# Time mix with four exponents from one difference and chunk-major products, and a last attention batch without a second pass over its context

### What is the reference?

```python
def _wkv(time_decay, time_first, k, v):
    w = -jnp.exp(time_decay)
    def step(carry, kv_t):
        aa, bb, pp = carry
        kk, vv = kv_t
        ww = time_first + kk
        p = jnp.maximum(pp, ww)
        e1 = jnp.exp(pp - p)
        e2 = jnp.exp(ww - p)
        out = (e1 * aa + e2 * vv) / (e1 * bb + e2)
        ww2 = pp + w
        p2 = jnp.maximum(ww2, kk)
        e1b = jnp.exp(ww2 - p2)
        e2b = jnp.exp(kk - p2)
        return ((e1b * aa + e2b * vv, e1b * bb + e2b, p2), out)
# time mix: x0 = layernorm(x); xn = layernorm of x0 with ln1_g, ln1_b; xk, xv, xr mix xn with xn shifted by one
# k, v, r = xk @ Wk.T, xv @ Wv.T, xr @ Wr.T;  x0 = x0 + (sigmoid(r) * wkv(k, v)) @ Wo.T
# cross attention, per batch and head: softmax((q k^T + q rel_k) * scale) (v + rel_v), 16 heads of 32
```

### What was edited?

Cross attention: each of the 32 chunks is visited once. The last batch projects keys and values in turn like the others, with the turns and weighings of batch 6 between them at four slots a pair; of its last six value units two run in its own period and four in the closing period, and only behind those come its turns and weighings, with no projection between them. Time mix: TensorE goes chunk by chunk over all four output groups and starts on a chunk when it is mixed (and, on the way back, when it is gated). VectorE makes one difference d = k - top(before) per group; ScalarE makes each of the four exponents as a Relu of d with sign and bias, then exp(-x); the four subtractions on VectorE and GpSimd go. The numerator is gated on GpSimd while the reciprocal runs, and the product with the reciprocal comes behind the sums of the next group.

```diff
--- before.py
+++ after.py
@@ -902,7 +902,7 @@
 T_GROUPS = 2 * KT_TILES + 2
 P_GROUPS = KT_TILES + 1
 S_JOBS = [(c, o) for c in range(NCH) for o in range(OCT)]
-VISITS = [(b, c, "kv") for b in range(B - 1) for c in range(NCH)] + [(B - 1, c, kind) for kind in "kv" for c in range(NCH)]
+VISITS = [(b, c) for b in range(B) for c in range(NCH)]
 
 
 def keys_of_chunk(c):
@@ -920,16 +920,28 @@
     return range(0, TPC + 1) if c == 0 else range(TPC * c + 1, TPC * (c + 1) + 1)
 
 
+def key_units(q):
+
+    b, c = VISITS[q]
+    return [("k", q, b, c, g) for g in range(KC)]
+
+
+def value_units(q):
+
+    b, c = VISITS[q]
+    return [("v", q, b, c, kt) for kt in tiles_of_chunk(c)]
+
+
 def units_of_visit(q):
-
-    b, c, kinds = VISITS[q]
-    ks = [("k", q, b, c, g) for g in range(KC)] if "k" in kinds else []
-    vs = [("v", q, b, c, kt) for kt in tiles_of_chunk(c)] if "v" in kinds else []
-    return vs + ks if q == 0 else ks + vs
-
-
-VISITS_OF = [range(p * NCH, (p + 1) * NCH) for p in range(B + 1)]
-UNITS = [[u for q in VISITS_OF[p] for u in units_of_visit(q)] for p in range(B + 1)]
+    return value_units(q) + key_units(q) if q == 0 else key_units(q) + value_units(q)
+
+
+UNITS = [[u for c in range(NCH) for u in units_of_visit(b * NCH + c)] for b in range(B - 1)]
+LAST = (B - 1) * NCH
+HELD = [u for q in (LAST + 2, LAST + 3) for u in value_units(q)]
+BEFORE_END = 2
+UNITS += [units_of_visit(LAST) + units_of_visit(LAST + 1) + key_units(LAST + 2) + key_units(LAST + 3) + HELD[:BEFORE_END],
+          HELD[BEFORE_END:]]
 ORDER = [u for units in UNITS for u in units]
 NUMBER = {u: n for n, u in enumerate(ORDER)}
 
@@ -937,7 +949,7 @@
 def on_dve(unit):
 
     kind, q, b, c, j = unit
-    return kind == "k" and (c == 0 or (b == B - 1 and c == 1))
+    return kind == "k" and c == 0
 
 
 def counted(of):
@@ -947,28 +959,27 @@
 
 K_NTH, V_NTH = counted(lambda u: u[0] == "k"), counted(lambda u: u[0] == "v")
 K_DVE_NTH, K_ACT_NTH = counted(on_dve), counted(lambda u: u[0] == "k" and not on_dve(u))
-LAST_OF_VISIT = [units_of_visit(q) for q in range(len(VISITS))]
 
 
 PAIR_SLOTS = (18, 23, 28, 33, 38, 43, 48)
+LAST_PAIR_SLOTS = (17, 21, 25, 29, 33, 37, 41)
 
 
 def period(p):
 
     slots = 2 * len(UNITS[p])
-    at = [[] for _ in range(slots + 8)]
-    put = lambda slot, item: at[min(slot, slots + 7)].append(item)
+    at = [[] for _ in range(slots + 20)]
+    put = lambda slot, item: at[slot].append(item)
     order = "ptrs"
-    if p == B - 1:
-        turns, weighs = (lambda j: 16 + j // 2), (lambda kt: turns(2 * kt + 1) + 1)
-        scored, spread = (21, 22, 24, 25, 27, 28, slots, slots), 31
-    elif p == B:
-        turns, weighs = (lambda j: 12 + j // 2), (lambda kt: max(turns(2 * kt + 1) + 1, 2 * kt + 4))
-        scored, spread = (), slots + 4
+    if p == B:
+        turns, weighs = (lambda j: slots + j // 2), (lambda kt: slots + kt + 2)
+        scored, spread = (), slots + 17
     else:
         order = "trps"
-        turns = lambda j: (13, 14, 15, 16)[j] if j < 4 else PAIR_SLOTS[j // 4 - 1] + j % 4
-        weighs, scored, spread = (lambda kt: PAIR_SLOTS[kt // 2]), (23, 28, 33, 38, 43, 48, 54, 56), 52
+        pairs = LAST_PAIR_SLOTS if p == B - 1 else PAIR_SLOTS
+        turns = lambda j: (13, 14, 15, 16)[j] if j < 4 else pairs[j // 4 - 1] + j % 4
+        weighs = lambda kt: pairs[kt // 2]
+        scored, spread = ((21, 25, 29, 33, 39, 41, 47, 49), 45) if p == B - 1 else ((23, 28, 33, 38, 43, 48, 54, 56), 52)
     if p >= 1:
         for kt in range(P_GROUPS):
             put(weighs(kt), ("p", kt))
...
@@ -1137,9 +1148,9 @@
             for p, ba, items in PERIODS:
                 for c in range(NCH):
                     q = p * NCH + c
-                    if 2 <= q:
+                    if 2 <= q < len(VISITS):
                         load_ctx(sp, q)
-                    if ba >= 0 and c == {B - 1: 3, B: 2}.get(p, 1):
+                    if ba >= 0 and c == 1:
                         exchange_near(sp, ba)
                     if c == 3 and p + 1 < B:
                         load_corr(sp, p + 1)
@@ -1604,16 +1615,16 @@
     p3, p4 = padded("pow_past"), padded("pow_now")
     over_xn = Region(nc, s.xn_at)
     p1, p2 = over_xn.tensor("pow_out_past", [P, KC, B, SQ]), over_xn.tensor("pow_out_now", [P, KC, B, SQ])
-    wneg, p_now = m.tensor("wneg", [P, KC]), m.tensor("p_now", [P, 2, B, SQ])
+    wneg, wpos, nfirst = (m.tensor(n, [P, KC]) for n in ("wneg", "wpos", "nfirst"))
+    den = m.tensor("den", [P, 2, B, SQ])
     assert m.at <= s.fwk_at, m.at - s.fwk_at
 
     sum_v, sum_1 = kp, fade
-    num, out_now = diff, xa
-    den = p_now
+    step_of_k, num, out_now = diff, diff, xa
 
     tr = Turned(nc, sem, s, "b9_", vec, "ln1_g", "ln1_b")
-    names = ("mixed k_ps v_ps r_ps k_in v_in gate_in pads dve_step decay_exp top_done a_dve a_pool "
-             "exps num_pool out_done gated y_ps x_done").split()
+    names = ("mixed k_ps v_ps r_ps k_in v_in gate_in pads dve_step decay_exp biases top_done rectified "
+             "exps num_pool num_done num_gated gated y_ps x_done").split()
     S = {n: sem("b9_" + n) for n in names}
     bank = s.bank
     row = lambda ap: ap.rearrange("p b q -> p (b q)")
@@ -1623,34 +1634,47 @@
         def _(pe):
             tr.tensor(pe, nm)
             for i, (x, wn, done) in enumerate(((xk, "awk", "k_ps"), (xv, "awv", "v_ps"), (xr, "awr", "r_ps"))):
-                pe.wait_ge(S["mixed"], KC * (i + 1))
                 pe.wait_ge(s.loaded[wn], 16)
-                for o in range(KC):
-
-                    pe.wait_ge(tr.ready, KC)
-                    if i == 2:
-                        pe.wait_ge(S["k_in"], o + 1)
-                    linear_to_features(nc, bank(4 * ((i + 1) % 2) + o), w[wn], o, x[:].rearrange("p c b q -> p c (b q)")).then_inc(S[done], 1)
+                pe.wait_ge(tr.ready, KC)
+                if i == 2:
+                    pe.wait_ge(S["k_in"], KC)
+                for c in range(KC):
+                    pe.wait_ge(S["mixed"], KC * i + c + 1)
+                    for o in range(KC):
+                        last = nc.tensor.matmul(bank(4 * ((i + 1) % 2) + o), w[wn][:, c, o * P:(o + 1) * P],
+                                                x[:, c].rearrange("p b q -> p (b q)"), start=(c == 0), stop=(c == KC - 1))
+                        if c == KC - 1:
+                            last.then_inc(S[done], 1)
             pe.wait_ge(s.loaded["awo"], 16)
-            pe.wait_ge(S["gated"], KC)
-            for t in range(NT):
-                pe.wait_ge(S["v_in"], KC)
-                linear_to_tokens(nc, bank(t), gate[:].rearrange("p c b q -> p c (b q)"), t, w["awo"], 0, D).then_inc(S["y_ps"], 1)
+            pe.wait_ge(S["v_in"], KC)
+            for c in range(KC):
+                pe.wait_ge(S["gated"], c + 1)
+                for t in range(NT):
+                    last = nc.tensor.matmul(bank(t), gate[:, c].rearrange("p b q -> p (b q)")[:, t * P:(t + 1) * P], w["awo"][:, c, :],
+                                            start=(c == 0), stop=(c == KC - 1))
+                    if c == KC - 1:
+                        last.then_inc(S["y_ps"], 1)
 
         @block.scalar
         def _(act):
             act.wait_ge(s.loaded["vecs"], 16)
-            nc.scalar.activation(wneg[:], vec("decay"), ACT.Exp).then_inc(S["decay_exp"], 1)
+            nc.scalar.activation(wpos[:], vec("decay"), ACT.Exp).then_inc(S["decay_exp"], 1)
             tr.scalar(act, xa)
             split = lambda b: b.rearrange("p (b q) -> p b q", b=B)
             for o in range(KC):
                 act.wait_ge(S["k_ps"], o + 1)
                 nc.scalar.copy(kp[:, o, :, 1:], split(bank(4 + o))).then_inc(S["k_in"], 1)
+            act.wait_ge(S["biases"], 1)
             for o in range(KC):
-                act.wait_ge(S["a_dve"], 2 * o + 2)
-                act.wait_ge(S["a_pool"], 2 * o + 2)
-                for x in (p3[:, o, :, 1:], p4[:, o, :, 1:], p1[:, o], p2[:, o]):
-                    nc.scalar.activation(x, x, ACT.Exp).then_inc(S["exps"], 1)
+                act.wait_ge(S["top_done"], 2 * o + 2)
+                col = lambda x: x[:, o:o + 1]
+                powers = ((p3[:, o, :, 1:], 1.0, col(wpos)), (p4[:, o, :, 1:], -1.0, col(wneg)),
+                          (p1[:, o], 1.0, col(vec("first"))), (p2[:, o], -1.0, col(nfirst)))
+                for x, sign, bias in powers:
+                    nc.scalar.activation(x, step_of_k[:, o], ACT.Relu, scale=sign, bias=bias).then_inc(S["rectified"], 1)
+                for k, (x, _, _) in enumerate(powers):
+                    act.wait_ge(S["rectified"], 4 * o + k + 1)
+                    nc.scalar.activation(x, x, ACT.Exp, scale=-1.0).then_inc(S["exps"], 1)
                 act.wait_ge(S["v_ps"], o + 1)
                 nc.scalar.copy(vp[:, o, :, 1:], split(bank(o))).then_inc(S["v_in"], 1)
             for o in range(KC):
@@ -1663,10 +1687,6 @@
             for x, v in ((kp, PAST), (vp, 0.0), (p3, 0.0), (p4, 0.0)):
```

(37 more changed lines are left out.)

### What did one profiled run look like?

One profiled execution on the slowest core, in us unless ns is written; L12 is line 12 of the kernel. 1 busy time (PEld: TensorE's weight loads), 2 busy tenths in 40 slices (PEclk: granted clock), 3 DMA queues, 4 the chain that ended last, 5 costly groups with the idle time before them and its releaser, 6 DMA issues. The chain is left out here.

```text
span 1645.4 us, 26522 instructions
## 1 busy us (share of the span) xinstructions
PE 1447.2 (88%) x11120; PEld 1058.0 (64%) x11120; DVE 748.9 (46%) x1280; ACT 486.1 (30%) x804; POOL 556.5 (34%) x312
## 2 busy tenths in 40 slices
PE   7778987377988989999999999999998897827995
PEld 3556865243544778888888887888886574413873
DVE  2455279989535342332323323223232314995833
ACT  0323312141112214243252432434333251402612
POOL 6101048756424042232231331322323333534911
PEclk9778966688997999999999999999999999868997
DMA  6300030010101421011011110111111116003000
GB/s 239 147 8 1 0 141 1 0 71 1 77 0 58 142 67 59 30 52 52 31 58 35 52 54 31 54 53 38 51 43 59 44 59 263 0 1 122 1 0 26
DMA packets 50101, 91.29 MB, mean 55 GB/s; under 512 B 28600, under 2 KB 41664, under 8 KB 46912
## 3 DMA queue, kind: packets, MB, share of 16 engines
q1 hardware_dynamic: 49984, 89.60, 15.4%
HBM read 79.89 MB, written 9.70 MB: 54 GB/s over the span
## 5 line engine op out<-in xcount | busy, mean ns | idle before, releaser
L1162 POOL TENSOR_TENSOR ctx_hi<-ctx_raw,one 128x1536 fp32r<-128x1536 f32 (+1 forms) x36 | 102.9, 2858 | 602.1 <-DMA ctx_raw<-in_ctx 409.3
L1344 ACT COPY ET<-PS 128x512 f32<-128x512 f32 (+1 forms) x224 | 129.8, 586 | 292.8 <-PE PS L1258 224.3
L1447 DVE TENSOR_SCALAR_CACHE_REDUCE E<-PS 128x384 f32<-128x384 f32 (+1 forms) x256 | 131.8, 571 | 177.4 <-PE PS L1235 176.8
L1416 DVE TENSOR_TENSOR V<-PS,vbias 128x512 f32<-128x512 f32 (+1 forms) x104 | 71.8, 691 | 218.7 <-PE PS L1202 218.6
L1258 PE MATMUL PS<-ident,E 128*128 128x128 f32 (+1 forms) x832 | 124.7, 275 | 9.1 <-ACT ET L1344 8.8
L1165 POOL TENSOR_TENSOR ctx_raw_r<-ctx_raw,ctx_hi 128x1536 fp32r<-128x1536 f32 (+1 forms) x36 | 131.3, 3648 | 2.8
L1202 PE MATMUL PS<-wv_lo,ctx_hi 128*128 128x512 f32 (+1 forms) x416 | 127.8, 407 | 0.0
L1202 PE MATMUL PS<-ctx_raw_r,wk_hi 128*128 128x384 f32 (+1 forms) x512 | 127.3, 354 | 0.0
L1351 ACT ACTIVATE E<-E,peak 128x1601 f32<-128x1601 f32 x64 | 103.5, 1623 | 68.4 <-DVE peak L1452 68.4
L1202 PE MATMUL PS<-ctx_hi,wk_hi 128*128 128x384 f32 (+1 forms) x512 | 120.6, 357 | 2.3 <-POOL ctx_raw_r L1165 2.3
L1202 PE MATMUL PS<-wv_hi,ctx_hi 128*128 128x512 f32 (+1 forms) x416 | 120.7, 412 | 0.8 <-issue 0.8
(11 more groups left out here) (282 smaller groups left out, 2350.1 us busy)
## 6 DMA issues: line engine op xcount, KB each, us to landing
ctx_raw<-in_ctx SPq DMA_DIRECT2D x27, 768.0 KB, 4.4
ctx_raw<-in_ctx_first SPq DMA_DIRECT2D x9, 900.0 KB, 4.5
rel_scr<-rel_out SPq DMA_DIRECT2D x8, 640.0 KB, 3.6
fwk<-in_fwk SPq DMA_DIRECT2D x1, 4096.0 KB, 25.4
fwv<-in_fwv SPq DMA_DIRECT2D x1, 4096.0 KB, 12.4
corr<-rel_scr SPq DMA_DIRECT2D x64, 48.0 KB
p_scr<-E SPq DMA_DIRECT2D x16, 192.0 KB, 2.3
near<-p_scr SPq DMA_DIRECT2D x64, 48.0 KB
```

Of the source, the lines that this page charges most:

```text
L1162: nc.gpsimd.tensor_tensor(ctx_hi[r][:, :, 0:n], ctx_raw[r][:, :, 0:n], one[:].unsqueeze(1).broadcast_to([P, KC, n]), ALU.mult).then_inc(S[ ...
L1344: nc.scalar.copy(ET[0:n, j % ET_RING, :], src[0:n, :]).then_inc(S["et_out"], 1)
L1416: v.tensor_tensor(V[0:rows, at % V_RING, :], bank(4 + NUMBER[unit] % 2)[0:rows, :], vbias[0:rows, :], ALU.add).then_inc(S["v_out"], 1)
L1447: v.tensor_scalar(E[:, p, k0:k0 + n], bank(r)[:, 0:n], 1.0, None, ALU.mult, ALU.max, accum_out=tops[:, p, c:c + 1]).then_inc(S["s_out"], 1)
```

### How fast was the old version?

| | before |
|---|---|
| time, median of 3 | 1644.86 us (1644.79 to 1652.54) |
| the profiled execution | 1647.27 us, its span 1645.4 us |
| granted TensorE clock, mean | 0.921 |
| PE busy | 1447.2 us (88%) |
| DVE busy | 748.9 us (46%) |
| POOL busy | 556.5 us (34%) |
| ACT busy | 486.1 us (30%) |
| last period with turns of batch 6 between key projections | 1246 to 1305 us of the span |
| second visit of the last batch's context, and its turns | 1310 to 1373 us |
| time mix | 1397 to 1499 us |

### What was expected?

TensorE was taken to set the time in the last two attention periods. From 1644.9 us, minus 5 for the last batch and minus 10 for the time mix gave about 1629 us, range 1620 to 1639 us.

### Faster or slower?

New time over old: 0.983, so faster.

The kernel takes 1618.86 us (median of 4 runs, 1617.34 to 1620.06) where it took 1644.88 us in the runs beside them: the ratio is 0.983, 95% interval 0.9801 to 0.986. That is 26 us faster; the forecast was 16 us, and the time lies 1.1 us under its range.

A forecast was written before the change was run, and what follows sets the result against it.

The forecast's parts named there:

- the forecast gain of the last batch: Cross attention, last two attention periods: waits removed less idle time given back, net minus 5 us.
- some 12 us of waits: Last two attention periods: TensorE's waits for the transposition bank and before the last scores should go, some 12 us.
- the price of the 14 pairs: Last two attention periods: TensorE waits 9.5 us, 14 times, for the single transposition bank; its matrix work stays the same.
- The slow products: Last batch: products behind the wait before the last scores run slower, 1.48 us against 0.91; no separate gain stated.
- The 6 us given back: Last scores to first turn needing every exponential: 20.2 us, four value units of 2.8 us and part of a fifth, 6 idle.
- The time mix: forecast minus 10 us: Time mix: VectorE's closing 13 us begin near 1476 where they began at 1485, minus 10 us.
- The key products: Time mix: chunk by chunk they begin near 1402 instead of 1405.5, minus 3.5 us.
- The exponents: Time mix: VectorE's 21.7 us on exponents become a scan and one difference per group, about 8 us in all.
- The sums: Time mix: they cannot really go on before 1433, keep eight operations, 9.9 us a group, and end near 1474.
- one product per token tile: End of time mix: the last gated chunk leaves only this much projection, so VectorE's closing part begins near 1476.
- The late weights: Weights that now load before the tail: expected to give a little, with no size stated.
- The way to a slower kernel: Closing turns at ScalarE's copy latency, 3 us not 1.85, add 16 us; doubled passes eat time-mix gain: 1652 us; slower 0.04.

### Why was the prediction wrong: the forecast gain of the last batch was three times too small?

**The main cause.** Of the 26 us, 17 come from the cross attention's last batch, and of these 14.5 from one thing: the 28 turns (transpositions) of the batch before no longer stand in pairs on one bank of PSUM, the memory that TensorE writes and ScalarE copies from. Putting them back in pairs, with all else as in the kernel after, took 1633.96 us instead of 1618.86 us and made the last batch 14.5 us longer. The new cross attention with the old time mix measured 16.6 us faster than before, the new time mix with the old cross attention 8.4 us.

**The last batch: forecast minus 5 us, in the traces minus 17.1 us.** The forecast took away some 12 us of waits (9.5 for the bank, 2.1 for the last scores, some slow products) and gave 6 us back for the exponentials, which is 6 and was put as 5. The step that failed is the price of the 14 pairs: it was taken as the 9.5 us of idle time in the profile, with TensorE's matrix work the same in amount. It measured 14.5 us. The number of products did stay at 1607, but their busy time fell from 131.7 to 124.4 us. A pair held the next projection back by 1.69 us: the first turn ran for 0.60 us, then came the visible wait of 0.68 us, and 0.42 us behind the start of the second turn the projection went on. Two turns in slots of their own cost 0.35 us each, as each overlaps the products around it. So a pair cost 0.99 us more, not 0.68.

**The slow products.** The last scores, which waited 2.15 us for VectorE, took 1.48 us instead of 0.90, and the first value products behind them 1.97 us instead of 1.09. The granted clock of TensorE was 0.52 from 1309.0 to 1312.5 us, the lower of its two levels for nearly all of this time, after TensorE had stood for 2.15 us; it was 1.00 in the same place of the kernel after, where this wait is gone. Read from the starts of the products, the low clock cost 1.6 us, which the forecast named and gave no term of its own.

**The 6 us given back: 2.5 us.** The forecast read 20.2 us from the last scores to the next full turn as the length of the way over maxima and exponentials, and set 14.2 us of value products against it. In the kernel before the exponentials did end after 20.05 us, but this way was longer than it need be: VectorE's scaling of the maxima took 3.20 us beside GpSimd's split of a chunk of the second visit, and the slow scores cost 0.6 us. The scaling took 0.17 us in a run of the kernel before in which GpSimd waited with the split until the maxima were there. In the kernel before it ended at 1315.91 us, just behind the split at 1315.88. By the Trainium skill ("SBUF — State Buffer", "Who interferes with whom") VectorE and GpSimd share one pair of ports as an exclusive lock: a VectorE operation in a two-port mode, which a tensor_scalar such as this scaling can enter, and one of GpSimd hold it for the whole instruction, and the later one blocks until it is free. Both runs agree. Without a second visit the split is gone, the last scores are followed by the end of the exponentials after 16.5 us instead of 20, and TensorE waits 2.54 us. Held back in the kernel before, the split changed no time (1644.67 us in one run), as value products filled TensorE there for 19 us anyway. A pause of 1.1 us within the closing turns came on top, for which the profile shows no cause and which no row of before announced.

**The second visit itself.** Its four loads and splits cost GpSimd 26 us of busy time and the time of the kernel little. What is left of the 17.1 us beside the pairs is 2.6 us. The trace has about 3 us for it: 1.6 us of slow products, 1.0 us because two weighings in a row take 1.04 us where two apart take 0.59 us each (7 times), and 0.4 us of waits other than those of the pairs (4.1 us gone, among them the wait of the last scores and 0.81 us for a split early in the batch, and 3.7 us new). These shares were read from the trace and not measured one by one.

**The time mix: forecast minus 10 us, in the traces minus 10.9, alone measured 8.4.** The size was right, but the steps of the forecast give 9 us (VectorE's closing part at 1476 instead of 1485 us), and two errors on the way there cancel, which is luck. The key products did begin 3.5 us earlier, as said. They also took 3.0 us less, since the granted clock in their first 8.5 us was 1.00 instead of 0.65; in two other runs of the new time mix, with the same 1.1 us of waiting ahead of them, they took 15.5 and 15.7 us instead of 14.0, so part of this belongs to the execution. The exponents fell from 21.7 us to 7.5 us, as said. The value products, all ready together, did hold the sums: VectorE stood 6.77 us, and with these products by group the stage was 5.9 us shorter and the kernel took 1613.8 us. The sums then took 9.07 us a group for the last two, not 9.9, as GpSimd's product for the gate runs beside the reciprocal and no longer beside two-input operations; the sums ended 4.4 us earlier in the stage than forecast. In turn the closing projection was not down to one product per token tile: the third chunk's division stands behind the fourth group's sums, so two chunks followed, in 8.83 us at a granted clock of 0.81 (TensorE had stood 3.9 us before them), and VectorE's closing part began 5.7 us behind the last division where 2 us were forecast. So it began at 78.1 us of the stage where 78.8 was forecast, and itself took 12.8 us instead of 13.8. With the exponents of before the kernel took 1627.45 us and the stage 9.7 us more: they are most of the gain, and the chunk-wise products and the early gating 1.2 us.

**The late weights**, from which the forecast hoped for a little, load earlier and brought nothing: the stretch from the end of the cross attention to the time mix is 23.82 us in both traces.

**The way to a slower kernel** was forecast as closing turns at 3 us a step, held up by ScalarE's copies, against an estimate of 1.85 us. It did not come: with no projection between, a step takes 1.61 us (1331.55 to 1333.16). By the code these turns use three banks in turn, and the trace shows no wait for a copy among them.

### What carries over to other kernels?

Price a wait on the bottleneck engine by when the next useful instruction starts with it and without it, not by the idle time in the row: here 0.99 us against 0.68 us, 14 times. A short step whose result another engine must fetch from its bank belongs between long products and not beside its twin on the same bank. When inputs are taken chunk by chunk over all output groups, all outputs come at the end: do it where the input is late (here the keys), and not where the consumer is waiting for the first output (here the values, 5.9 us).

### What did the runs show of the hardware that was not expected?

An operation of VectorE on 128 x 8 elements took 3.20 us instead of 0.17 us because it came 0.3 us behind the start of a 3.50 us operation of GpSimd. A reduction of VectorE to 128 x 8 elements that began 0.1 us behind the same start was not held and took 0.19 us, so not every operation is. Operations with two inputs of 128 x 512 in the time mix take 1.77 us beside GpSimd, where one ahead of it takes 0.75 us. Four transpositions among projections delay the next product by 0.35 us; two groups of four back to back among weighings, on different banks, take 1.03 us (1331.55 to 1332.58), half as much again per group.
